# A token-mix, attention-like and low-rank FFN tower on one core: zeroing, row order, a short correlation and an earlier flag read

### Which function is being tuned?

```python
# x: (16, 1024) token ids; 16 tokens back, embedding 64 wide
x16 = transpose(wte[shifted(idx)]).reshape(b, t, 16 * 64)
h = tanh(x16 @ w1 + b1) @ w2 + b2               # (16, 1024, 1024)
# attention by autocorrelation of the normalised row
f = rfft(layernorm(h)); corr = irfft(f * conj(f))
weights, delay = top_k(corr, 6); tmp_corr = softmax(weights)
h = h + sum(roll(xh, delay) * tmp_corr)
# low-rank update
y = layernorm(h)
h = h + y @ W.T + bias + sum_e(w[e] * ((y @ A[e].T) @ Bf[e].T))
```

### Which lines change?

- VectorE zeroes the extra tile in two halves, one early in the prologue and one in step 0, and GpSimd no longer does it in step 1.
- In step 1 the row of g that belongs to the constant (g_hi, g_lo) is made before its 64 rows, and its DMAs have a semaphore of their own.
- The correlation of step 16 is 8 small products: 8 shifts by multiples of 64 against 65 columns, from one tile loaded once. It stands after the last tile of the step, and the scaled transposes stand before that tile. VectorE reduces the 8 rows in step 17, TensorE turns the 8 maxima into a row, and VectorE takes their maximum.
- In step 16 ScalarE and VectorE take tile 6 ahead of the copies of the scaled transposes, and VectorE scales h ahead of a copy.
- SyncE reads the flag before it waits for the last stores.

```diff
-        lagged = [sb(f"lagged{i}", [P, L], F32R) for i in range(2)]
+        lagged = sb("lagged", [P, L + 5 * LAGS + 1])
+        lag_max = sb("lag_max", [KC, 1])
-        def hankel(c):
+        def shifted_up(c):
+            return lagged[:, P * c:P * c + (KC - 1) * LAGS + 1:LAGS]
+        def shifted_down(c):
+            first = (P * c - LAGS) % L
+            return lagged[:, first:first + LAGS + 1]
...
-            for n in range(2):
-                width = L - P * n
-                sp.dma_start(lagged[n][:, 0:width].bitcast(F32), bass.AP(xbar_twice.tensor, 512 * n + 1, [[1, P], [1, width]])).then_inc(hankel_in, 16)
-            sp.wait_ge(extra_zeroed, 1)
+            sp.dma_start(lagged[:, :], bass.AP(xbar_twice.tensor, 0, [[1, P], [1, L + 5 * LAGS + 1]])).then_inc(hankel_in, 16)
+            sp.wait_ge(extra_zeroed, 2)
...
-            for q in range(4):
-                sp.wait_ge(stored[q], 16 * (2 * NSEQ + (q == 3)))
+            def all_stored():
+                for q in range(4):
+                    sp.wait_ge(stored[q], 16 * (2 * NSEQ + (q == 3)))
             sp.wait_ge(flag_set, 1)
             need = sp.value_load(flag[0:1, 0:1], min_val=0, max_val=1)
             with sp.If(need != 0):
+                all_stored()
...
+            all_stored()
...
                 if in_step(1, g, u):
-                    pool.memset(extra[:, :, :].bitcast(F32), 0.0).then_inc(extra_zeroed, 1)
...
                 if in_step(1, g, u):
+                    act.wait_ge(g_done, 1)
+                    nc.scalar.copy(g_hi, o_ps[E:E + 1, 0:2, :].rearrange("p a n -> p (a n)")).then_inc(g_hi_set, 1)
                     act.wait_ge(row0_in, 16 * 5)
-                    act.wait_ge(g_done, 1)
                     nc.scalar.copy(w_hi[E:P, :], o_ps[0:E, 0:2, :].rearrange("p a n -> p (a n)")).then_inc(g_hi_set, 1)
-                    nc.scalar.copy(g_hi, o_ps[E:E + 1, 0:2, :].rearrange("p a n -> p (a n)")).then_inc(g_hi_set, 1)
...
+            nc.vector.memset(extra[:, 0:2, :].bitcast(F32), 0.0).then_inc(extra_zeroed, 1)
             dve.wait_ge(pad_in, 16)
...
+            def largest_lags():
+                dve.wait_ge(acf_done, 1)
+                nc.vector.reduce_max(lag_max[:, :], conv_ps[0:KC, 0:LAGS], AX.X).then_inc(acf_kept, 1)
             def least_gap():
-                dve.wait_ge(acf_done, 1)
-                nc.vector.reduce_max(verdict[0:1, 1:2], conv_ps[0:1, :], AX.X).then_inc(acf_kept, 1)
+                dve.wait_ge(acf_done, 2)
+                nc.vector.reduce_max(verdict[0:1, 1:2], mix_ps[0:1, 3 * P:3 * P + KC], AX.X).then_inc(acf_kept, 1)
...
+                if in_step(0, g, u):
+                    nc.vector.memset(extra[:, 2:4, :].bitcast(F32), 0.0).then_inc(extra_zeroed, 1)
...
+                if mid and not in_step(1, g, u):
+                    scale_h()
                 if mid and not front:
                     keep_h_lo(1)
-                if mid and not in_step(1, g, u):
-                    scale_h()
-                if back and not front and not mid:
+                if back and not front:
                     tile_out(c, u, 6)
...
                 for c in range(KC):
-                    mm(conv_ps[0:1, :], xbar_col_r[:, c:c + 1], hankel(c), start=(c == 0), stop=(c == KC - 1))
-                for c in range(KC):
-                    last = mm(mix_ps[0:1, 3 * P:3 * P + 1], xbar_col[:, c:c + 1], xbar_col[:, c:c + 1], start=(c == 0), stop=(c == KC - 1))
+                    last = mm(conv_ps[0:KC, 0:LAGS + 1], shifted_up(c), shifted_down(c), start=(c == 0), stop=(c == KC - 1))
                 last.then_inc(acf_done, 1)
+            def largest_in_a_row():
+                pe.wait_ge(acf_kept, 1)
+                tr(mix_ps[0:1, 3 * P:3 * P + KC], lag_max[:, :], ident_sb[0:KC, 0:KC]).then_inc(acf_done, 1)
...
                     odd_tile(2)
-                    xbar_correlation()
-                    transpose_scaled()
                     even_tile(3)
                     four_rank_terms(3)
+                    transpose_scaled()
                     odd_tile(3)
+                    xbar_correlation()
```

More of the change, by code:

```diff
@@ L50 @@
 NX = 8
+LAGS = 64
 def ge(eng, sem, count):
@@ L146, in tower_kernel @@
         xbar_col = sb("xbar_col", [P, KC])
-        xbar_col_r = sb("xbar_col_r", [P, KC], F32R)
         g_ones = sb("g_ones", [1, P])
@@ L166, in tower_kernel @@
         g_hi, g_lo = u_hi[1][96:97, :], u_lo[1][96:97, :]
-        def hankel(c):
-            tile = (P * c + 512) > L
-            return lagged[tile][:, P * c - 512 * tile:P * c - 512 * tile + 512]
+        def shifted_up(c):
[3 more added lines that the diff above has]
+            return lagged[:, first:first + LAGS + 1]
         g_hT = odd[:, 0:T]
@@ L239, in tower_kernel @@
         extra_zeroed = sem("extra_zeroed")
+        g_row_in = sem("g_row_in")
         acf_done = sem("acf_done")
@@ L317, in load_wT, with row_in @@
                 sp.dma_start(wT_sb[:, c:c + 2, :], wT[P * c:P * (c + 2), :].rearrange("(c p) n -> p c n", p=P)).then_inc(wT_in[c // 2], 16)
-            def row_in(n, row):
-                sp.dma_start(extra[n:n + 1, 0, :].bitcast(F32), row.bitcast(F32)).then_inc(row0_in, 16)
+            def row_in(n, row, landed):
+                sp.dma_start(extra[n:n + 1, 0, :].bitcast(F32), row.bitcast(F32)).then_inc(landed, 16)
             sp.dma_start(ids_sb[:, :], ids).then_inc(ids_in, 16)
@@ L345, in _ @@
             for n, row in ((0, b_hi), (1, b_lo), (5, bias_hi), (6, bias_lo), (7, bias_hi)):
-                row_in(n, row)
-            sp.wait_ge(g_hi_set, 2)
+                row_in(n, row, row0_in)
+            sp.wait_ge(g_hi_set, 1)
             for n in (2, 4):
[L349 to L352, removed]
+                row_in(n, g_hi, g_row_in)
+            sp.wait_ge(g_lo_set, 1)
+            row_in(3, g_lo, g_row_in)
+            sp.wait_ge(row0_in, 16 * 5)
+            sp.wait_ge(g_row_in, 16 * 3)
             for q in range(NT // 2):
@@ L621, in step @@
                     take_tanh(1)
-                if back and (front or mid):
+                if back and front:
                     tile_out(c, u, 6)
@@ L713, in _ @@
             nc.vector.tensor_reduce(xbar_col[:, :], prod[:, :, :], AX.X, ALU.add).then_inc(mom_kept, 1)
-            dve.wait_ge(mom_kept, 4)
-            nc.vector.tensor_copy(xbar_col_r[:, :], xbar_col[:, :]).then_inc(xbar_step, 1)
             def tile_out(c, pc, i):
@@ L736, in keep_xa @@
                 nc.vector.tensor_copy(xa_sb, sum_ps[0:E + 1, 0:ER]).then_inc(xa_kept, 1)
+            def largest_lags():
+                dve.wait_ge(acf_done, 1)
+                nc.vector.reduce_max(lag_max[:, :], conv_ps[0:KC, 0:LAGS], AX.X).then_inc(acf_kept, 1)
             def least_gap():
-                dve.wait_ge(acf_done, 1)
-                nc.vector.reduce_max(verdict[0:1, 1:2], conv_ps[0:1, :], AX.X).then_inc(acf_kept, 1)
-                dve.wait_ge(acf_kept, 1)
-                nc.vector.scalar_tensor_tensor(verdict[0:1, 2:3], mix_ps[0:1, 3 * P:3 * P + 1], 1.0 - 1.0 / 512, verdict[0:1, 1:2],
+                dve.wait_ge(acf_done, 2)
+                nc.vector.reduce_max(verdict[0:1, 1:2], mix_ps[0:1, 3 * P:3 * P + KC], AX.X).then_inc(acf_kept, 1)
+                dve.wait_ge(acf_kept, 2)
+                nc.vector.scalar_tensor_tensor(verdict[0:1, 2:3], conv_ps[0:1, LAGS:LAGS + 1], 1.0 - 1.0 / 512, verdict[0:1, 1:2],
                                                ALU.mult, ALU.subtract).then_inc(acf_kept, 1)
@@ L757, in g_lo_halves @@
             def g_lo_halves():
+                dve.wait_ge(g_hi_set, 1)
+                nc.vector.tensor_tensor(g_lo, gb, g_hi.bitcast(F32), ALU.subtract).then_inc(g_lo_set, 1)
                 dve.wait_ge(row0_in, 16 * 5)
-                dve.wait_ge(g_hi_set, 1)
+                dve.wait_ge(g_hi_set, 2)
                 nc.vector.tensor_tensor(w_lo[E:P, :], gw, w_hi[E:P, :].bitcast(F32), ALU.subtract).then_inc(g_lo_set, 1)
-                dve.wait_ge(g_hi_set, 2)
-                nc.vector.tensor_tensor(g_lo, gb, g_hi.bitcast(F32), ALU.subtract).then_inc(g_lo_set, 1)
             def give_verdict():
@@ L785, in step @@
                     nc.vector.reduce_max(verdict[:, 3:4], cert_max[:, :], AX.X).then_inc(v_dve, 1)
+                    largest_lags()
                 def keep_et_lo():
@@ L1087, in xbar_correlation @@
             def xbar_correlation():
-                pe.wait_ge(hankel_in, 32)
-                pe.wait_ge(xbar_step, 2)
+                pe.wait_ge(hankel_in, 16)
                 pe.wait_ge(shifts_added, 2 * NSEQ)
                 for c in range(KC):
-                    mm(conv_ps[0:1, :], xbar_col_r[:, c:c + 1], hankel(c), start=(c == 0), stop=(c == KC - 1))
-                for c in range(KC):
-                    last = mm(mix_ps[0:1, 3 * P:3 * P + 1], xbar_col[:, c:c + 1], xbar_col[:, c:c + 1], start=(c == 0), stop=(c == KC - 1))
```

(6 more changed lines are left out.)

### What did one profiled run look like?

One profiled execution on the slowest core, in us unless ns is written; L12 is line 12 of the kernel. 1 busy time (PEld: TensorE's weight loads), 2 busy tenths in 40 slices (PEclk: granted clock), 3 DMA queues, 4 the chain that ended last, 5 costly groups with the idle time before them and its releaser, 6 DMA issues.

```text
span 395.6 us, 6715 instructions
## 1 busy us (share of the span) xinstructions
PE 376.6 (95%) x1860; PEld 272.9 (69%) x1860; DVE 276.4 (70%) x602; ACT 241.0 (61%) x362; POOL 216.8 (55%) x284
## 2 busy tenths in 40 slices
PE   1999699999999999999999999999999999999993
PEld 0664377777777777777778777777777777777661
DVE  2746448686877778686868677777868686776752
ACT  2525266676766675766667676757666676764642
POOL 6773847657374738576574748374756755321300
PEclk9999989999999999999999999999999999999997
DMA  8893015654555555545545455555554554455575
GB/s 207 234 344 109 12 39 223 231 204 172 203 219 222 226 208 200 216 178 217 216 174 214 186 222 225 225 213 184 206 210 194 193 226 164 203 212 235 205 305 216
DMA packets 28884, 80.01 MB, mean 202 GB/s; under 512 B 7290, under 2 KB 8586, under 8 KB 28868
## 3 DMA queue, kind: packets, MB, share of 16 engines
q1 hardware_dynamic: 24160, 75.34, 48.5%
q0 software_dynamic: 4096, 4.20, 5.4%
q10 hardware_dynamic: 612, 0.27, 0.3%
HBM read 12.40 MB, written 67.12 MB: 201 GB/s over the span
## 4 chain that ended last, share of the span: by engine, by line
PE 85%; POOL 7%; issue 4%; DVE 2%; DMA 0%; ACT 0%; POOLq 0%; DVEq 0%
PE o_ps L1108 47%; PE conv_ps L1197 14%; PE conv_ps L1203 7%; PE o_ps L1134 7%; POOL gathered L410 5%; PE sum_ps L1171 2%; PE sum_ps L1183 2%; PE mix_ps L1183 2%; PE sum_ps L1147 2%; PE et_ps L1161 2%; POOL extra L430 1%; DVE obuf L723 1%; DMA ids_sb<-in_ids 0%; PE conv_ps L1093 0%; PE et_ps L1152 0%
## 5 line engine op out<-in xcount | busy, mean ns | idle before, releaser
L410 POOL DMA_INDIRECT gathered<-in_wte,idx_now x128 | 127.9, 999 | 44.1 <-issue 34.3
L523 ACT ACTIVATE obuf<-o_ps,mean_sb,a_sb 128x512 f32<-128x512 f32 x128 | 99.6, 778 | 75.2 <-PE o_ps L1134 46.9
L723 DVE TENSOR_SCALAR obuf<-o_ps,a_sb,mean_sb 128x512 f32<-128x512 f32 x128 | 102.4, 809 | 53.2 <-PE o_ps L1108 28.7
L1108 PE MATMUL o_ps<-w_hi,u_hi 128*128 128x512 f32 x256 | 110.6, 432 | 0.0
L1108 PE MATMUL o_ps<-w_hi,u_lo 128*128 128x512 f32 x256 | 101.3, 396 | 0.0
L1108 PE MATMUL o_ps<-w_lo,u_hi 128*128 128x512 f32 x256 | 101.3, 396 | 0.0
L1197 PE MATMUL conv_ps<-et_hl,shift_hi 128*128 128x512 f32 x256 | 66.2, 402 | 2.9 <-DVE hT L802 2.9
L1108 PEld LDWEIGHTS o_ps<-w_hi,u_hi 128*128 128x128 f32 x256 | 48.3, 189 | 21.5 <-issue 12.2
L1197 PEld LDWEIGHTS conv_ps<-et_hl,shift_hi 128*128 128x128 f32 x256 | 48.6, 190 | 15.6 <-DVE hT L802 3.6
L1108 PEld LDWEIGHTS o_ps<-w_lo,u_hi 128*128 128x128 f32 x256 | 48.1, 188 | 11.4
L1108 PEld LDWEIGHTS o_ps<-w_hi,u_lo 128*128 128x128 f32 x256 | 48.4, 189 | 6.8
(11 more groups left out here) (133 smaller groups left out, 427.8 us busy)
## 6 DMA issues: line engine op xcount, KB each, us to landing
out<-obuf SPq DMA_DIRECT2D x127, 512.0 KB, 2.8
h_all<-in_wT SPq DMA_DIRECT2D x4, 1024.0 KB, 7.1
gathered<-in_wte,idx_now POOLq DMA_INDIRECT x128
aT_sb<-in_aT SPq DMA_DIRECT2D x1, 1024.0 KB, 11.2
bfT_sb<-in_bfT SPq DMA_DIRECT2D x1, 1024.0 KB, 12.1
obuf<-in_w SPq DMA_DIRECT2D x2, 256.0 KB
lagged<-xbar_twice SPq DMA_DIRECT2D x1, 512.0 KB, 3.7
out<-obuf SPq DMA_DIRECT2D x2, 256.0 KB, 3.0
```

The source lines that it names most:

```text
L410: pool.indirect_dma_start(gathered[p][:, i, :], None, wte, bass.IndirectOffsetOnAxis(ap=idx_now[p][:, i:i + 1].bitcast(U32), axis=0),).the ...
L523: nc.scalar.activation(obuf[:, q, i % 2, 0:512], o_ps[:, 2 * (i % 2), :], ACT.Identity, bias=mean_sb[pc][:, i:i + 1], scale=a_sb[pc][:, i: ...
L723: nc.vector.tensor_scalar(obuf[:, q, i % 2, 512:L], o_ps[:, 2 * (i % 2) + 1, :], a_sb[pc][:, i:i + 1], mean_sb[pc][:, i:i + 1], ALU.mult, ...
L1108: last = mm(o_ps[:, 2 * (i % 2) + n, :], lhsT, rhs[:, 512 * n:512 * (n + 1)], start=(i % 2 == 0 and f == 0), stop=(i % 2 == 1 and f == len ...
```

### How long did it take before?

| what | value |
|---|---|
| time, median of 3 runs | 398.06 us (397.5 to 399.4) |
| time of the profiled execution | 397.39 us |
| span of that execution | 395.6 us |
| TensorE busy | 376.6 us, 95% |
| VectorE busy | 276.4 us, 70% |
| ScalarE busy | 241.0 us, 61% |
| GpSimd busy | 216.8 us, 55% |
| mean granted TensorE clock | 0.991 |
| share of the chain that ended last | TensorE 85%, GpSimd 7%, issue 4%, VectorE 2% |

### Did it help?

New time over old: 0.9853, so faster.

| what | before | changed |
|---|---|---|
| median on the same chip | 398.44 us (4 runs) | 392.06 us (4 runs) |
| ratio | | 0.9853, 95% interval 0.9806 to 0.9899 |
| time of the profiled execution | 397.39 us | 392.17 us |
| its span | 395.6 us | 390.1 us |
| TensorE busy | 376.6 us | 373.7 us |

What follows compares the result with a forecast made beforehand. TensorE, busy for 95% of the span, was taken to bound the kernel, with the change acting only at both ends. Gains of 2.4 + 1.2 + 1.3 + 1.2 = 6.1 us gave 392.0 us, range 389.8 to 395.0.

Steps and rivals of the forecast that it cites:

- Step 1, the size: Step 1: without GpSimd's zeroing, TensorE's idle time before the second convolution half shrinks by 2.4 us; kept clock adds 1.2.
- Step 1, the mechanism: Step 1: without GpSimd's zeroing beta comes about 3.4 us earlier and the convolution restarts near 46.9 us, giving 2.4.
- Step 1, the clock: Second convolution half of step 1: a shorter pause keeps the granted clock, worth 1.1 to 1.7 us, counted as 1.2.
- VectorE's zeroing in idle time: VectorE's own zeroing of the extra tile falls into its idle time.
- The order of g's rows moves nothing: The new row order of g moves nothing that is waited for.
- Step 16: Step 16: 65-column products take about 1.0 us instead of 2.4, and the transposes find their input ready: 1.3 us gained.
- step 17: Step 17: the small reduction gives 0.2 us back to an eviction, the extra transpose takes it again: 0.
- The end: Kernel's end: reading the flag and branching under the last stores saves about 1.2 us.
- The rival that was named: GpSimd's gap stays, clock falls, step 16's transposes make TensorE wait 2 to 3 us: about 400.5 us; chance of slower 0.01.

Runs made afterwards that it cites:

- the first comparison: The whole change against the kernel before, on the same chip: 392.06 us against 398.44, 4 runs each, ratio 0.9853.
- the second: The whole changed kernel run again against the kernel before: 392.22 us (4 runs) against 397.53 (23 runs), ratio 0.9895.
- the first pair of profiles: The profiled executions of the kernel before and the whole changed kernel: 397.39 and 392.17 us, spans 395.6 and 390.1 us.
- the first profile: The profiled execution of the whole changed kernel, set against that of the kernel before: 392.17 us against 397.39.

### Why was the prediction right, and which steps of it were not?

The changed kernel took 392.06 us, where 392.0 was forecast with a range of 389.8 to 395.0. The main cause of the gain is the zeroing's move from GpSimd to VectorE, which shortens GpSimd's part of step 1 and, in five of six profiles, keeps TensorE's clock there. With the zeroing alone moved, the kernel took 395.93 us against 398.47 on the same chip (ratio 0.9919, interval 0.9884 to 0.9954). With the zeroing alone put back into the changed kernel it took 395.48 us against 392.22. The whole change gave 6.4 us in the first comparison and 5.3 us, by the medians, in the second. The short correlation is 1.3 us of it and the early flag read 1.3 us, both by the traces.

**Step 1, the size (forecast 2.4 us of idle time and 1.2 us of clock, 3.6 in all).** The size holds roughly. The zeroing's move alone gave 2.5 us by the medians and 3.2 us by the ratio (interval 1.8 to 4.6), and putting it back cost 3.3 us by the medians and 1.9 us by the ratios. In the traces the stretch from the second convolution half of step 0 to the first tile of step 2 takes 28.3 and 31.6 us with GpSimd zeroing and 24.4 to 26.8 us in the six profiles with VectorE zeroing. In the first pair of profiles it is 28.30 against 26.20, 2.1 us.

**Step 1, the mechanism: here a step failed.** The forecast took the whole gap from 24.41 to 34.97 us on GpSimd for the zeroing's. It let beta, for which VectorE waits, come 3.4 us earlier, and the convolution restart near 46.9 us. The gap has two parts. The zeroing's 3.5 us go, and a pause of 7.7 to 9.9 us stays ahead of GpSimd's first instruction of step 1 in all six profiles without the zeroing; behind a zeroing put back it stood again with 8.11 us. In the first profile beta came 1.05 us earlier and the restart was at 48.17, 1.11 us earlier; GpSimd resumed 1.67 us earlier, and a late gather (TensorE waited 1.60 us for it in step 1) delayed the variance by 1.3 us. What had to be asked of the row with a 7.02 us idle time and no releaser is what it would do if the instruction ahead of it were gone. The pause's cause stays open: a load of 0.69 MB that ran at the same time was moved away, and the pause stayed at 8.54 us. The loads issued before step 0, which end at 28.3 to 30.3 us, were not moved in any run.

**Step 1, the clock: right, and larger than it was counted.** The forecast gave 1.2 us for the clock of 0.80 over 49.3 to 58 us. Before, TensorE idled 2.89 us, and the next 12 products took 4.61 us, with a granted clock of 0.57 and 0.58 over the stretches from 50 to 54 us; in the changed kernel they took 3.05 us at 1.00, so 1.56 us are clock. With the zeroing put back the stretches from 50 to 56 us stand at 0.50 and 0.51, around an idle time of 2.89 us. These are the two levels, 1.2 and 2.4 GHz, and values between them are stretches that hold both. The Trainium skill ("TensorE: Matmul & The Clock Gate", Part 1) lists the same two states, 1.2 GHz for an idle or cold engine and 2.4 GHz for a busy one; the stretches at 0.50 and 1.00 here agree. The clock fell in both profiles with GpSimd zeroing and in one of the six with VectorE zeroing. Idle times are a loose guide to a fall: after 1.79 us there was none, after 1.90 us there was one.

**VectorE's zeroing in idle time: right.** Each half took 1.76 us (a memset of 128 x 2048). Behind the one in step 0, at 25.29 us, VectorE was idle again for 1.66 us before its next work. With the one in the prologue the start up to the second convolution half of step 0 took 24.97 us against 25.43.

**The order of g's rows moves nothing: nearly right.** With the old order and the new zeroing TensorE waited 0.28 us for the extra rows in step 2; with the new order there is no such wait. It was a missed term of at most 0.3 us.

**Step 16 (forecast 1.3 us, and 0 for step 17).** From the first tile of step 2 to the last eviction the three profiles with the long correlation have 335.4 to 335.5 us, and the five with the short one 334.0 to 334.3: 1.3 us. The correlation and lag 0's product fell from 2.5 to 1.08 us. The new order of step 16's evictions and scaling went in and out with them, so its own share isn't shown. The start of step 17 then waits 0.39 us, since ScalarE's and VectorE's copies are now just behind TensorE. Against that and a transpose of 0.17 us stands the least gap's reduction on VectorE ahead of an eviction, which fell from 0.67 to 0.14 us; how far they balance isn't measured one by one.

**The end (forecast 1.2 us): right.** From the last store's landing to the end of the span it is 1.77 us in each of the three profiles that read the flag behind the stores, and 0.48 us in each of the five that read it under them: 1.3 us. From the last eviction to the end the former have 6.0 to 6.5 us and the latter 4.6 to 5.1. In the first pair of profiles that is 1.5 us, because the last store also landed 0.5 us sooner behind its issue and was issued 0.3 us later behind the eviction. The times alone (393.13 us with the late read, 392.22 without) don't separate this part.

**The rival that was named (about 400.5 us).** Its first condition held: a gap on GpSimd stayed. Its others, a clock that falls and 2 to 3 us of new waits in step 16, did not in the changed kernel's two profiles; the wait there is 0.39 us.

The terms of 3.6, 1.3 and 1.2 sum to 6.1 us. In the first pair of profiles the same three stretches gave 2.1, 1.4 and 1.5, 5.0 in all, and 0.5 us came from an earlier start, which no term held. The forecast was right by its terms' rough sizes, while one step, beta's time, missed by 2.4 us in that pair. That the median met the forecast within 0.1 us is luck: runs of the changed kernel differ by 3.6 us.

### What carries over to other kernels?

A short idle time of TensorE costs twice when the clock falls behind it. Here a restart 1.11 us earlier came with 1.56 us less for the 12 products behind it, so read the granted clock of the stretch behind a wait before pricing the wait. Work that belongs to no engine in particular goes to the one with idle time in that stretch, even where the old engine looks less busy over the whole span (55% against 70% here). At a kernel's end, whatever needs no store's result, such as a flag read and a branch, can run while the last stores are under way.

### What did the runs show of the hardware that was not expected?

- GpSimd paused 7.0 to 9.9 us between its last gather, or the zeroing behind it, and its next instruction in step 1, in all eight profiles. The profile names no releaser. It stays without the zeroing and with the 0.69 MB load moved away. Without the zeroing it ended 2.7 to 3.4 us behind a 16 KB packet of an instruction queue, which itself came at the end of the early loads; whether either is the cause is not shown.
- The same program started up differently from execution to execution: 24.97 and 24.75 us to the second convolution half of step 0 for the changed kernel, and 24.8 to 28.2 us over all profiles.
- A fall of the clock after nearly the same idle time differed between executions (1.79 us: 1.00; 1.90 us: 0.50 in the window from 50 to 52 us). The kernel before, which idled 2.89 us there in its profile, ran at mean clocks from 0.986 to 0.998 in 23 runs.
- Eight fp32 products of 65 columns with 8 weight columns took 1.08 us, against 2.02 for eight fp32r products of 512 columns with one.
